# Deviations and products of the first stage in halves, and a first routing by three groups

### What is the reference?

```python
x = x + tanh(g_xattn[0]) * L0_xattn(layernorm(x), ctx, ctx)   # correlation, softmax over 8 delays, weighted shifts of values
x = x + tanh(g_ffn[0])   * L0_ffn(layernorm(x))               # 8 experts, each token goes to the one of highest probability
x = x + tanh(g_xattn[1]) * L1_xattn(layernorm(x), ctx)        # 16 heads of 8 channels, softmax
x = x + tanh(g_ffn[1])   * L1_ffn(layernorm(x))               # 8 experts, each token goes to two, by the sum of two channels
# L0_xattn: the correlation's mean over heads and positions needs only the sums over
# tokens of layernorm(x) and of ctx, times Wq and Wk
# L0_ffn: logits = x @ router_w + router_b; route = softmax(logits)
#   out = where(argmax(route) == e, (silu(a) * g) @ w2[e], out) * max(route);  a, g = split(x @ w1[e])
```

### What does the change do?

- Stage one: statistics, deviation (by GpSimd's power) and the products of x go in two halves; the second half's weights are made after the first two context sums. The products stand between the context's transposes. The product for the key's sums comes before that for the query's, and the fused weights (wvo) after both. ScalarE takes the exponential ahead of the fused weights and the copies of the key. The fill of the key tile with ones goes from GpSimd to VectorE.
- First routing: deviations for groups 0 and 1, then 2, then 3, each right behind its statistics; ScalarE normalises groups 0 and 1, VectorE 2 and 3.
- The values of the second attention are made behind the expert tiles of the first layer, not during the ranks.
- The slot's tile is found by rounding in one step, and some steps of the chain are merged or put later.
- `spread` (seven VectorE steps from the statistics to mean and variance) and `root` (GpSimd: variance to the power -0.5, then one product) stood in the kernel before, for later stages; they replace `rstd` (VectorE alone) here.
- The numbers of fillers change, and fillers are added between the new steps.

```diff
@@ -76,7 +76,9 @@
 
 
 
-    WARM = (20, 22, 30, 10, 44, 12, 3, 3, 2, 4, 6, 2, 18)
+    WARM = (26, 14, 16, 10, 18, 12, 3, 3, 2, 4, 6, 2, 18)
+    A_WARM = 4
+    V_WARM, B_WARM = (20,), (4, 2, 2, 2, 8)
@@ -422,10 +426,9 @@
             eng.wait_ge(s("c0"), 4)
             eng.memset(vpad[:, :, :, :, HD:HD + 1], 1.0).then_inc(s("consts"), 1)
 
-            eng.wait_ge(s("consts"), 1)
-            eng.memset(ks[64:96, :, :, :].rearrange("p a h t -> p (a h t)").bitcast(f32), ONES).then_inc(s("consts"), 1)
-
-            eng.wait_ge(s("consts"), 2)
+            for half in range(2):
+                root(eng, ROOT_A[half], half * NB // 2, (half + 1) * NB // 2)
@@ -434,40 +437,47 @@
             eng.tensor_scalar(b2a[:, :], b2a[:, :], half_gate[0:NE, :], None, ALU.mult).then_inc(s("b2pair"), 1)
             eng.wait_ge(s("b2pair"), 3)
             eng.dma_start(b2pair_d, b2a[:, :]).then_inc(s("b2pair_d"), 16)
-            eng.wait_ge(s("b2pair_d"), 16)
         PO.append(consts)
 
 
         def a_stats(eng):
             c = chain(eng, "dve")
-            for b in range(NB):
-                if b % GB == 0:
-                    eng.wait_ge(s(f"x_in{b // GB}"), 16)
-                i = stats(eng, slice(b, b + 1))
-            c.link(i)
-            rstd(eng, c, RSTD_A)
+            eng.memset(ks[64:96, :, :, :].rearrange("p a h t -> p (a h t)").bitcast(f32), ONES).then_inc(s("key_ones"), 1)
+            for half in range(2):
+                for b in range(half * NB // 2, (half + 1) * NB // 2):
+                    if b % GB == 0:
+                        eng.wait_ge(s(f"x_in{b // GB}"), 16)
+                    i = stats(eng, slice(b, b + 1))
+                c.link(i)
+                spread(eng, c, half * NB // 2, (half + 1) * NB // 2)
         DV.append(a_stats)
 
-        def a_weights(eng):
+        def a_csum(eng):
+
             eng.wait_ge(s("first_consts"), 3)
-            eng.tensor_tensor(ohr[:, :, :], onehot_b[:, :, :], bc(RSTD, 2, NB), ALU.mult).then_inc(s("ohr"), 1)
-        DV.append(a_weights)
-
-        def a_csum(eng):
-
+
+            def weighted(half):
+                b = slice(half * NB // 2, (half + 1) * NB // 2)
+                eng.wait_ge(s("rstd"), RSTD_A[half])
+                eng.tensor_tensor(ohr[:, b, :], onehot_b[:, b, :], bc(RSTD[:, b], 2, NB), ALU.mult).then_inc(s("ohr"), 1)
+
+            weighted(0)
             for g in range(G):
+                if g == 2:
+                    weighted(1)
                 eng.wait_ge(s("ctxT"), g + 1)
                 i = eng.reduce_sum(sumsT[:, 1, g * GB:(g + 1) * GB], ctxT[:, g * GT:(g + 1) * GT].rearrange("p (b t) -> p b t", t=T), AX)
             i.then_inc(s("csum"), 1)
         DV.append(a_csum)
 
-        XSUM, WVO, SUMST, QKSUM = 1, 2, 3, 4
+        XSUM, KSUM, SUMST, QSUM, WVO = 1, 2, 3, 4, 5
 
         def a_pe(eng):
             eng.wait_ge(s("first_consts"), 1)
             warm(eng, bank[7], WARM[0])
             eng.wait_ge(s("first_consts"), 2)
-            for g in range(G):
+
+            def turned(g):
                 eng.wait_ge(s(f"ctx{g}"), 16)
                 if g >= 2:
                     eng.wait_ge(s("ctxT"), g - 1)
@@ -475,27 +485,34 @@
                     i = eng.transpose(bank[g % 2][:, j * T:(j + 1) * T], ctx_s[:, g * GB + j, :], ident[:, :])
                 i.then_inc(s("ctxTp"), 1)
 
-            eng.wait_ge(s("ohr"), 1)
-            for b in range(NB):
-                eng.matmul(bank[4][0:NB, 0:D], ohr[:, b, :], x[:, b, :], start=(b == 0), stop=False)
-            i = eng.matmul(bank[4][0:NB, 0:D], NMR, onesf[:, :], start=False, stop=True)
-            i.then_inc(s("a_products"), 1)
+            def summed(half):
+                lo, hi = half * NB // 2, (half + 1) * NB // 2
+                eng.wait_ge(s("ohr"), half + 1)
+                for b in range(lo, hi):
+                    eng.matmul(bank[4][0:NB, 0:D], ohr[:, b, :], x[:, b, :], start=(b == 0), stop=False)
+
+            turned(0)
+            warm(eng, bank[7], A_WARM)
+            summed(0)
+            for g in range(1, G):
+                turned(g)
+            summed(1)
+            eng.matmul(bank[4][0:NB, 0:D], NMR, onesf[:, :], start=False, stop=True).then_inc(s("a_products"), 1)
+            eng.wait_ge(s("csum"), 1)
             eng.wait_ge(s("w0"), 16 * 8)
-            eng.matmul(bank[3][:, 0:128], wv0[:, :], wo0[:, :], start=True, stop=True)
-            eng.matmul(bank[3][:, 128:256], bv_col[:, 0:1].broadcast_to((128, 128)), wo0[:, :], start=True, stop=False)
-            eng.matmul(bank[3][:, 128:256], onesf[0:1, :], bo_row[:, :], start=False, stop=True).then_inc(s("a_products"), 1)
-            eng.wait_ge(s("sums"), 1)
-            eng.transpose(bank[5][:, 0:NB], sums[:, :], ident[0:NB, 0:NB]).then_inc(s("a_products"), 1)
-            eng.wait_ge(s("sumsT"), 1)
-            eng.wait_ge(s("csum"), 1)
-            for j, w in enumerate((wq0, wk0)):
+            for j, w in ((1, wk0), (0, wq0)):
+                if j == 0:
+                    eng.wait_ge(s("sums"), 1)
+                    eng.transpose(bank[5][:, 0:NB], sums[:, :], ident[0:NB, 0:NB]).then_inc(s("a_products"), 1)
+                    eng.wait_ge(s("sumsT"), 1)
                 eng.matmul(bank[6 + j][0:NB, 0:128], sumsT[:, j, :], w[:, :], start=True, stop=False)
-                i = eng.matmul(bank[6 + j][0:NB, 0:128], len_row[0:1, 0:NB], bqk[0:1, j, :], start=False, stop=True)
-            i.then_inc(s("a_products"), 1)
+                eng.matmul(bank[6 + j][0:NB, 0:128], len_row[0:1, 0:NB], bqk[0:1, j, :], start=False, stop=True).then_inc(s("a_products"), 1)
+            eng.matmul(bank[4][:, 0:128], wv0[:, :], wo0[:, :], start=True, stop=True)
+            eng.matmul(bank[4][:, 128:256], bv_col[:, 0:1].broadcast_to((128, 128)), wo0[:, :], start=True, stop=False)
+            eng.matmul(bank[4][:, 128:256], onesf[0:1, :], bo_row[:, :], start=False, stop=True).then_inc(s("a_products"), 1)
 
             eng.wait_ge(s("ctxT"), G)
             eng.wait_ge(s("w1"), 16 * 9)
-            eng.wait_ge(s("wvo"), 1)
             for g in range(G):
                 i = eng.matmul(bank[g], wk1[:, :], ctxT[:, g * GT:(g + 1) * GT], start=True, stop=True)
@@ -508,18 +525,16 @@
                 eng.activation(ctxT[:, g * GT:(g + 1) * GT], bank[g % 2], ACT.Copy).then_inc(s("ctxT"), 1)
             eng.wait_ge(s("a_products"), XSUM)
             eng.activation(sums[:, :], bank[4][0:NB, 0:D], ACT.Copy).then_inc(s("sums"), 1)
-            eng.wait_ge(s("a_products"), WVO)
-            eng.wait_ge(s("tg"), 1)
-            eng.wait_ge(s("w1"), 16 * 9)
-            eng.activation(wvo[:, :], bank[3][:, 0:128], ACT.Copy, scale=tg[:, 0:1])
-            eng.activation(bvo[:, :], bank[3][:, 128:256], ACT.Copy, scale=tg[:, 0:1]).then_inc(s("wvo"), 1)
             eng.wait_ge(s("a_products"), SUMST)
             eng.activation(sumsT[:, 0, :], bank[5][:, 0:NB], ACT.Copy).then_inc(s("sumsT"), 1)
+            eng.wait_ge(s("corr"), 1)
+            eng.activation(sm[:, 3, :], sm[:, 0, :], ACT.Exp, bias=sm[:, 2, 0:1], scale=1.0 / (H * T)).then_inc(s("corre"), 1)
+            eng.wait_ge(s("a_products"), WVO)
+            eng.activation(wvo[:, :], bank[4][:, 0:128], ACT.Copy, scale=tg[:, 0:1])
+            eng.activation(bvo[:, :], bank[4][:, 128:256], ACT.Copy, scale=tg[:, 0:1]).then_inc(s("wvo"), 1)
+            eng.wait_ge(s("w1"), 16 * 9)
             eng.activation(wo1[:, :], wo1[:, :], ACT.Copy, scale=tg[:, 1:2])
             for g in range(G):
-                if g == 2:
-                    eng.wait_ge(s("corr"), 1)
-                    eng.activation(sm[:, 3, :], sm[:, 0, :], ACT.Exp, bias=sm[:, 2, 0:1], scale=1.0 / (H * T)).then_inc(s("corre"), 1)
                 eng.wait_ge(s("kproj"), g + 1)
                 eng.activation(parts[:, g, 0, :], bank[g], ACT.Copy).then_inc(s("k1"), 1)
@@ -630,7 +650,10 @@
                 eng.wait_ge(s("x1"), g + 1)
                 for j in range(GB):
                     i = stats(eng, slice(g * GB + j, g * GB + j + 1))
-            chain(eng, "dve").link(i)
+                if g >= 1:
+                    c = chain(eng, "dve")
+                    c.link(i)
+                    spread(eng, c, *SPREADS[g - 1])
         DV.append(ctxmix_dve)
@@ -654,26 +677,18 @@
             c.link(eng.tensor_scalar(tmp, src, 1.0 / n, (more + 0.5) / n - 0.5, ALU.mult, ALU.add))
...
-
-            def v_pe(eng):
-                for g in range(G):
-                    eng.wait_ge(s("xbT"), G)
-                    if g >= 2:
-                        eng.wait_ge(s("v"), g - 1)
-                    for j in range(GB):
-                        i = eng.matmul(bank[g % 2][:, j * 128:(j + 1) * 128], ctxT[:, g * GT + j * T:g * GT + (j + 1) * T], wv1[:, :],
-                                       start=True, stop=True)
-                    i.then_inc(s("vproj"), 1)
-                eng.wait_ge(s("v"), G)
-            PE.append(v_pe)
-
-            def v_act(eng):
```

(130 more changed lines are left out.)

2 lines of the change are left out of this document (removed).

### Where does the old version spend its time?

One profiled execution on the slowest core, in us unless ns is written; L12 is line 12 of the kernel. 1 busy time (PEld: TensorE's weight loads), 2 busy tenths in 40 slices (PEclk: granted clock), 3 DMA queues, 4 the chain that ended last, 5 costly groups with the idle time before them and its releaser, 6 DMA issues. The chain is left out here.

```text
span 363.4 us, 8230 instructions
## 1 busy us (share of the span) xinstructions
PE 308.8 (85%) x2862; PEld 253.2 (70%) x2873; DVE 195.0 (54%) x597; ACT 122.8 (34%) x277; POOL 158.6 (44%) x336
## 2 busy tenths in 40 slices
PE   6899978669988989977899989896385998897996
PEld 2547567569988988433568878663164998896995
DVE  3726958233434443264777878736822454544663
ACT  1244134101111113041776767784001232221332
POOL 8440000855565633234555555521272036564543
PEclk9699987989999999998999999999667899898999
DMA  7907995257999985417666663064189788896960
GB/s 207 344 2 227 400 288 159 60 178 215 325 313 311 304 176 110 133 50 171 142 149 164 151 136 92 5 183 141 45 294 203 267 272 276 250 311 224 273 209 23
DMA packets 42512, 70.73 MB, mean 195 GB/s; under 512 B 5604, under 2 KB 31247, under 8 KB 41311
## 3 DMA queue, kind: packets, MB, share of 16 engines
q1 hardware_dynamic: 35496, 59.90, 54.6%
q0 software_dynamic: 3664, 8.73, 9.4%
q10 hardware_dynamic: 3312, 1.58, 1.7%
HBM read 58.95 MB, written 10.96 MB: 192 GB/s over the span
## 5 line engine op out<-in xcount | busy, mean ns | idle before, releaser
L1173 PE MATMUL bank<-wring,prob 128*128 128x128 f32 x312 | 45.3, 293 | 9.9 <-DVE prob L1209 4.8
L1173 PEld LDWEIGHTS bank<-wring,prob 128*128 128x128 f32 x312 | 41.3, 206 | 11.4 <-DVE prob L1209 10.0
L1681 DVE TENSOR_REDUCE maxi<-pairA 128x8 f32<-128x1024 f32 x30 | 36.7, 1222 | 14.4 <-PE pairA L1581 13.0
L1069 POOL DMA_INDIRECT qs<-rows_b_d,inv_i x23 | 22.5, 976 | 43.9 <-DVE inv_i L750 37.4
L1653 ACT ACTIVATE prob<-pairB 128x1024 f32<-128x1024 f32 x30 | 30.7, 1025 | 14.5 <-PE pairB L1597 14.4
L1258 POOL DMA_INDIRECT out_x<-qs,inv_i x16 | 15.8, 987 | 45.2 <-DVE qs L1222 44.6
L1074 POOL DMA_INDIRECT back_d<-ysb,inv_i x23 | 22.7, 987 | 28.5 <-DVE ysb L1035 26.4
L1041 DVE COPY xtT<-bank 128x128 f32<-128x128 f32 x23 | 6.7, 292 | 42.9 <-PE bank L980 28.0
L990 PE MATMUL pairA<-xtT,wring 128*128 128x128 f32 x192 | 24.2, 279 | 4.9 <-issue 3.9
L990 PEld LDWEIGHTS pairA<-xtT,wring 128*128 128x128 f32 x192 | 22.4, 192 | 6.5 <-issue 5.1
L1222 DVE SCALAR_TENSOR_TENSOR qs<-bank,job,qs 128x128 f32 x39 | 13.6, 350 | 23.6 <-PE bank L1173 15.4
(11 more groups left out here) (324 smaller groups left out, 618.4 us busy)
## 6 DMA issues: line engine op xcount, KB each, us to landing
wring<-in_wts SPq DMA_DIRECT2D x39, 514.0 KB
wring<-in_wts SPq DMA_DIRECT2D x23, 768.0 KB
ks<-kparts_d SPq DMA_DIRECT2D x12, 192.0 KB
qs<-qparts_d SPq DMA_DIRECT2D x12, 192.0 KB
kparts_d<-parts SPq DMA_DIRECT2D x8, 192.0 KB, 2.7
qparts_d<-parts SPq DMA_DIRECT2D x8, 192.0 KB, 2.4
ctx_s<-kparts_d SPq DMA_DIRECT2D x6, 192.0 KB
ctxT<-qparts_d SPq DMA_DIRECT2D x6, 192.0 KB
```

Source lines behind the costliest of these rows:

```text
L1069: eng.indirect_dma_start(out=xt[:, t.x, :], out_offset=None, in_=rows_d["b"], in_offset=bass.IndirectOffsetOnAxis(ap=inv_i[:, 0, t.k:t.k + ...
L1173: j = eng.matmul(bank[1 + i % 2][:, 0:D], act[:, i % 2, c_, :], wring[:, i % RW, o:o + D], start=(c_ == 0), stop=(c_ == C1 - 1))
L1681: eng.reduce_max(maxi[:, at.half(0), :], scores_in(at.unit(0))[:, :, :].rearrange("p a (h t) -> p (a h) t", t=T), AX).then_inc(s("mx"), 1)
```

### What were the times without the change?

| | |
|---|---|
| time, median of 3 runs | 363.21 us |
| the profiled execution: its time, its span | 365.35 us, 363.4 us |
| PE busy, share of the span | 308.8 us, 85% |
| VectorE, GpSimd, ScalarE busy | 195.0, 158.6, 122.8 us |
| granted clock, mean | 0.933 |

### Did it help?

Run time went up by 0.66%.

The changed kernel takes 366.59 us (median of 26 runs, 363.06 to 372.95) against 365.18 us before (26 runs, 360.25 to 374.43). The ratio is 1.0066, 95% interval 1.0035 to 1.0098: no gain, but a small loss of about 2.4 us (0.0066 times 365), where 7.7 us less were forecast. The profiled execution took 368.83 us with a span of 367.1 us.

A forecast was written before the change was run, and what follows sets the result against it. The prediction took a chain of short steps, not a busy engine, to bound the kernel where changed; 3.6 us in mixing, 3.3 in routing and 0.8 before the gather gave 363.2 - 7.7 = 355.5 us, range 351.5 to 360.0.

The forecast's parts named there:

- the band comes some 3.8 us earlier: Stage one: split products give 1.5 us, reordering 1.3 us and the earlier exponential 1 us, so the band comes earlier.
- 3.6 us of it in the mixing: Stage one: mixing starts where TensorE's fillers end; with 14 instead of 21 that moves about 3.6 us, the gain counted.
- Routing, 3.3 us: First routing, first mixed sum to logits: about 13.5 us instead of 16.86, with short roots on GpSimd overlapping the mixing.
- From logits to gather, 0.8 us: Before the gather: three links removed, 0.2 us each, and value copies no longer ahead of the one-hot copy give 0.8 us.
- nothing lost: Behind the first layer's experts: value products land where TensorE only ran 43 fillers for 9.44 us, so they cost nothing.
- keep their rate: First layer's experts: the expert tiles start 7.7 us earlier and run at an unchanged rate.
- The feared half clock over the first three tiles, 10 us: Strongest way to slower: fewer fillers, first three expert tiles 6.8 us each instead of 3.4, 10 us lost, about 366 us.

### Why was the prediction wrong?

The main cause: one short VectorE instruction on the shortened chain of stage one landed inside a long GpSimd instruction and was held to its end. The band's second column, 0.21 us of work, took 4.59 us (20.95 to 25.54), because GpSimd's add of the bias to x (21.00 to 25.52) had started meanwhile. With the add held back until the column was written, and nothing else changed, the kernel took 357.14 us against 363.18 on the same chip, 6.0 us less, and the ratio to the kernel before went from 1.0081 to 0.9893. On another chip it was 0.9926. That is 5 to 6 of the some 10 us between the forecast and the result.

The Trainium skill, page "SBUF — State Buffer", section "Who interferes with whom", says that VectorE and GpSimd share a pair of ports to the memory, that whichever of an instruction of GpSimd and certain ones of VectorE starts first keeps it for its whole length, and that the multiplication by a scalar, where its operands allow it, and the operation on two inputs from that memory, against an instruction of GpSimd that reads there, are among these. The traces agree: the multiplication was held 4.4 us, an operation on two such inputs took 1.62 us under the held-back add where its neighbours take 0.68, while a copy from the accumulator banks ran its usual 0.28 us under the add before the change. Not every multiplication by a scalar is held: one of a single element on each of 16 partitions ran in 0.14 us under that same add (24.33 us).

Point by point:

- Stage one, "the band comes some 3.8 us earlier", and 3.6 us of it in the mixing: the order of the products did what was said, and more. The step that failed is that nothing else touched the chain. Up to the column it was 5.4 us ahead (its start is at 20.95 instead of 26.35 us); after it 1.0 us. The prediction also let the mixing start where TensorE's fillers end. They ended 4.8 us earlier (26.64 instead of 31.46), but the mixing waits for the band to come back from memory: from the issue of its transfer to the first mixing product it took 4.8 us before, 5.0 after and 5.3 with the add held back. So TensorE idled 3.93 us and mixed at half clock, and the first mixed sum came 0.63 us later than before, in a second profile of the changed kernel 1.5 us later. Before the change the same column started at 26.35 us, just when the add (21.75 to 26.25) had ended. The column hangs on VectorE's chain, the add on ScalarE's bias, which the change put behind the exponential. The column came 5.4 us earlier and the add 0.75, and so the column moved ahead of where the add ends.
- Routing, 3.3 us by a sum of the steps behind the last statistics: 1.0 us came (15.86 instead of 16.86 us, and 15.94 in the second profile). (The terms named add up to 13.0 us, not 13.5: 6.6 from the first mixed sum to the end of the last statistics in the kernel before, 1.6 of spreads and 4.8 behind. That is a small part.) The failed term is TensorE. It was counted with 0.6 us of transposes and 0.5 us of logits, but it runs its program in order: the last transposes wait behind two fillers and the logits of the group before until 48.23 us, 1.5 us after their input is there, and the logits of the last two groups take 1.85 us. Taking the 18 fillers of the routing away did not give the missing 2.3 us back. With the add held back it brought the last transposes 0.8 us forward, but the clock fell to half and it took 16.44 us in all; with the add in its place it took 15.75. What the order costs without fillers at full clock was not measured.
- From logits to gather, 0.8 us: in the first profile 0.39 us came, in the second 1.3 us (10.90 instead of 12.22), and 1.1 to 1.3 us in the three profiles with the add held back and these fillers in place. In the first, the eight fillers behind the logits ran at half clock (3.53 us) and TensorE began the ranks at 54.16 us, 1.0 us after their input, where it was idle before. In the second they took 1.89 us, and TensorE was idle again when the input came. Where the clock held, this term came in full and more.
- Values behind the experts, "nothing lost": the query products behind them did slow, 11.85 instead of 9.70 us, as the granted clock fell to 0.66 behind 18 fillers. With 36 fillers it was 10.16 us. Yet the first softmax took back nearly all of it, and 36 fillers changed the time by about 0.6 us, which the intervals do not tell from nothing. With 18 the stretch was 11.85, 12.12 and once 9.71 us in changed kernels with the add in its place, and 11.85 us with the values alone moved in the kernel before. The step missed a cost; it is small.
- The expert tiles "keep their rate": no run shows otherwise. From the first tile's product to the end of the last it took 78.6 and 76.1 us before, 82.6 and 76.8 us after, 75.6 to 81.1 with the add held back. The values go with the chip more than with the kernel: 79.3 to 81.4 us in the three kernels profiled on one chip, 75.6 to 77.3 in the six on two others.
- The feared half clock over the first three tiles, 10 us: it came over one tile at most. In the first profile the first three tiles' products took 2.05, 2.05 and 1.95 us, as before; in the second 3.68, 2.05 and 2.05 us, 1.6 us lost.

The sum at the gather: in the first profile 4.2 us are missed in stage one (0.6 lost instead of 3.6 gained), 2.3 in the routing and 0.4 from logits to gather, which leaves 0.8 us of the 7.7. In the second 5.1 and 2.4 us are missed and 0.5 us more than forecast come from logits to gather, which leaves 0.7.

The loss of some 2.4 us at the end means that about 3 us are given back behind the gather. In the second profiles of both kernels (361.35 us before and 362.72 after, on two chips) the changed one is 0.5 us ahead at the gather, 0.5 behind at the experts' last scatter, 1.3 behind at the first statistics after them and 2.0 behind at the first exponential of the softmax; its span is 1.9 us longer. About 0.9 us of what is given back is the later issue of the reload of x behind the experts (3.8 us after the last scatter of their rows instead of 2.9), some tenths the query products.

With the routing's fillers out the reload came 2.4 us after the scatter, and the kernel took 361.19 us instead of 363.18, with intervals that overlap. But the reload also came 2.4 us after the scatter in the kernel before with its values moved alone, so these fillers are not all that sets it. With the fillers out and the add held back the kernel took 354.22 us against 362.28 (six runs): the gather was 5.2 us earlier than in the kernel before and the time 1.6 per cent, 5.8 us, shorter, so nothing was given back. With the add alone held back the gather was 5.6 to 5.9 us earlier and the time, by the two ratios, 2.7 and 3.9 us shorter. Both pairs suggest that the fillers before the ranks cost some 2 us far behind them, but the intervals overlap, and how they would was not shown. That part stays open.

### What carries over to other kernels?

Before a chain on VectorE is sped up, list the long GpSimd instructions that its new times will fall into; a step of 0.2 us that meets one of 4.5 us costs more than the whole reordering brought. Such a hold does not show as a wait: it is a busy time far above the usual one for the size, so look at durations by form and at what else began at the same moment. The kernel before had such a row: a multiplication by a scalar of 128x16 elements at 9.31 us took 1.76 us under GpSimd's fill of the key tile (7.53 to 11.04), and 0.17 to 0.18 us elsewhere:

```profile
7.53 3.51 POOL L426 MEMSET ks<- 32x4096 f32 x1
...
9.31 1.76 DVE L265 TENSOR_SCALAR lnv<-lnv 128x16 f32<-128x16 f32 x1
```

And an engine that runs several groups' work in program order belongs in the sum as a queue, not by its last item alone.

### What did the runs show of the hardware that was not expected?

- The column lost by 0.05 us: its row begins at 20.95, behind its neighbour that runs until 21.03, and the add begins at 21.00. It did so in all four profiles of changed kernels with the add in that place (4.57 to 4.59 us).
- In the experts' stage of the first layer ScalarE starts 1.4 to 3.9 us after the products that it needs one to four times in an execution. The third tile is among them in nine of the eleven profiles, the 17th in six and the seventh in five. TensorE sometimes runs the next tile at half clock. At the 17th tile in the changed kernel's first profile ScalarE starts 2.2 us after the end of its products (123.69 + 1.95 us), and what released it is not in the profile:

```profile
123.69 1.95 PE L1033 MATMUL pairA<-xtT,wring 128*128 128x128 f32 x16
...
127.87 0.60 ACT L1071 ACTIVATE prob<-pairA 128x512 f32<-128x512 f32 x1 [4.38 <-remote]
128.65 0.29 DVE L1084 COPY xtT<-bank 128x128 f32<-128x128 f32 x1 [4.18 <-remote]
...
129.00 3.42 PE L1033 MATMUL pairB<-xtT,wring 128*128 128x128 f32 x16 [2.35 <-DVE xtT L1084]
```

- The kernels without the 18 fillers of the routing issue the reload of x, some 95 us later, 1.2 to 1.4 us sooner behind the last scatter than their neighbours with them (2.38 against 3.81, 2.37 against 3.62). It is 2.38 us too in the kernel before with its values moved alone, and 2.86 and 2.97 in the kernel before. In the program the reload waits until every scatter has landed. Why the time differs is open.
